# Another order of the work before the first scores, and query parts stacked by DMA

## The diff under test

In the new version pair 0 alone goes through output, normalization, query projection and `q_blk`, and the maxima of batch 0 begin after it. The output sums of pairs 1 to 7 are made one behind each of the maximum products 0 to 6. VectorE adds pairs 1 to 3 behind maximum 4 and pairs 4 to 7 behind maximum 8. GpSimd normalizes each of these two pieces with two wide operations where it had seven narrow ones. The matmuls with `wq3` and their copies are gone: ScalarE reads the query projection twice (rounded and full), GpSimd takes the difference, and SyncE stacks the three parts with 12 DMAs for each of three token ranges. The row of ones in `k_stack1` comes by DMA. The branches on the mask stand ahead of `q_blk` on VectorE and ahead of the work for pairs 1 to 7 on ScalarE. Some tiles are placed in another order.

```diff
-REST_UNITS = (11, 13, 15, 17, 18, 19)
+BIAS_ROW_UNIT = 8
+REST_INPUT_UNITS, REST_QUERY_UNITS = (11, 15), (13, 17)
+REST_SUM_UNITS = (4, 8)
...
-        q_f = sb("q_f", [3 * GR, NG, TOK], where=query)
+        q_f, q_lo = sb("q_f", [D, TOK], where=query), sb("q_lo", [D, TOK], F32R, query)
...
-        pieces = [range(1, HP + 1), range(HP + 1, NP)]
+        pieces = [range(1, HP), range(HP, NP)]
         piece_tokens = [slice(p.start * PT, p.stop * PT) for p in pieces]
+        query_tokens = [slice(0, PT)] + piece_tokens
...
+            def load_query_parts(i):
+                sp.wait_ge(sig["qa"], i + 1)
+                for n, part in enumerate((q_all, q_all, q_lo)):
+                    if n == 2:
+                        sp.wait_ge(sig["q_lo"], i + 1)
+                    for q in range(NG):
+                        sp.dma_start(q_parts[n * GR:(n + 1) * GR, q, query_tokens[i]].bitcast(F32),
+                                     part[q * GR:(q + 1) * GR, query_tokens[i]].bitcast(F32)).then_inc(q_in[i], 16)
...
             load_ctx(Batch(None, 2))
+            load_query_parts(0)
             wait(sp, sig["x1"], NP)
+            sp.wait_ge(sig["const"], 1)
+            sp.dma_start(k_stack[1][3 * GR:STK, :, :].bitcast(F32).rearrange("o g (a b) -> o (g a) b", b=CK),
+                         ones[0:1, 0:CK].unsqueeze(1).broadcast_to([1, NG * NC, CK])).then_inc(ones_in, 16)
             stack_keys(Batch(None, 1))
+            load_query_parts(1)
+            load_query_parts(2)
...
-                    pe.wait_ge(sig["ln_done"], 4)
+                    pe.wait_ge(sig["bias_all"], 1)
...
-            pe.wait_ge(sig["yg"], 4)
-            pe.wait_ge(sig["sq"], 2)
-            pe.wait_ge(k_f_done, 2 * NKB)
-            for j in range(1, NP):
-                o = st[0][0:PT, 1, (j - 1) * D:j * D] if j < HP else st[1][0:PT, 1, (j - HP) * D:(j - HP + 1) * D]
-                mamba_output(j, o, ms[0:PT, j:j + 1])
             pe.wait_ge(sig["xn"], NP + 1)
             pe.transpose(st[0][:, 0, 0:PT], xn2[:, 0, :], ident[0:PT, 0:PT]).then_inc(sig["u2_ps"], 1)
             pe.wait_ge(sig["u2"], 1)
             mm(st[0][:, 0, 128:128 + PT], wq_t, u2[:, 0:PT]).then_inc(sig["qa_ps"], 1)
-            for q in range(NG):
-                last = mm(st[1][0:3 * GR, 0, q * PT:(q + 1) * PT], wq3[:, q * 3 * GR:(q + 1) * 3 * GR], u2[:, 0:PT])
-            last.then_inc(sig["q_ps"], 1)
+            pe.wait_ge(flag_done, 1)
             pe.wait_ge(sig["bias"], 1)
-            pe.wait_ge(flag_done, 1)
-            mm(mx[0][0:PT, 0:D], ones[0:1, 0:PT], row_sb[:, DI:DI + D]).then_inc(sig["bias_row"], 1)
-            pe.wait_ge(sig["bias_all"], 1)
-            pe.wait_ge(sig["x1"], 1)
-            pe.wait_ge(sig["ln_done"], 2)
-            def rest_inputs():
-                pe.wait_ge(sig["q_f"], NG)
-                pe.wait_ge(sig["qa"], 1)
-                for i, piece in enumerate(pieces):
-                    pe.wait_ge(sig["xn"], NP + piece.stop)
-                    for j in piece:
-                        last = pe.transpose(st[i][:, 0, (j - piece.start) * PT:(j - piece.start + 1) * PT], xn2[:, j, :],
-                                            ident[0:PT, 0:PT])
-                    last.then_inc(sig["u2_ps"], 1)
-            def rest_queries():
-                for i, t in enumerate(piece_tokens):
-                    pe.wait_ge(sig["u2"], i + 2)
-                    mm(st[i][:, 1, 0:t.stop - t.start], wq_t, u2[:, t]).then_inc(sig["qa_ps"], 1)
-            def rest_parts(q):
-                for i, t in enumerate(piece_tokens):
-                    if q >= 2:
-                        pe.wait_ge(sig["q_f"], NG + 2 * (q - 2) + i + 1)
-                    elif q == 1:
-                        pe.wait_ge(sig["qa"], i + 2)
-                    mm(st[i][0:3 * GR, q % 2, 0:t.stop - t.start], wq3[:, q * 3 * GR:(q + 1) * 3 * GR], u2[:, t]) \
-                        .then_inc(sig["q_ps"], 1)
+            def rest_output(j):
+                if j == 1:
+                    pe.wait_ge(sig["yg"], 4)
+                if j == HP:
+                    pe.wait_ge(sig["sq"], 2)
+                i = j // HP
+                at = 384 + j if i == 0 else j
+                mamba_output(j, st[i][0:PT, 1, (j - pieces[i].start) * D:(j - pieces[i].start + 1) * D],
+                             st[i][0:PT, 1 - i, at:at + 1])
+            def output_bias_row():
+                pe.wait_ge(k_f_done, 2 * NKB)
+                mm(ms[0:PT, 0:D], ones[0:1, 0:PT], row_sb[:, DI:DI + D]).then_inc(sig["bias_row"], 1)
+            def rest_input(i):
+                piece = pieces[i]
+                pe.wait_ge(sig["xn_rest"], i + 1)
+                pe.wait_ge(sig["q_f"], 1)
+                for j in piece:
+                    last = pe.transpose(st[i][:, 0, (j - piece.start) * PT:(j - piece.start + 1) * PT], xn2[:, j, :],
+                                        ident[0:PT, 0:PT])
+                last.then_inc(sig["u2_ps"], 1)
+            def rest_query(i):
+                t = piece_tokens[i]
+                pe.wait_ge(sig["u2"], i + 2)
+                mm(st[i][:, 1, 0:t.stop - t.start], wq_t, u2[:, t]).then_inc(sig["qa_ps"], 1)
             for u in range(NU):
                 max_product(b0, u)
-                if u == REST_UNITS[0]:
-                    rest_inputs()
-                if u == REST_UNITS[1]:
-                    rest_queries()
-                if u in REST_UNITS[2:]:
-                    rest_parts(REST_UNITS.index(u) - 2)
+                if u < NP - 1:
+                    rest_output(u + 1)
+                if u == BIAS_ROW_UNIT:
+                    output_bias_row()
+                if u in REST_INPUT_UNITS:
+                    rest_input(REST_INPUT_UNITS.index(u))
+                if u in REST_QUERY_UNITS:
+                    rest_query(REST_QUERY_UNITS.index(u))
                 if u == FIRST_ROW_UNIT:
                     row_product(b0, 0)
+            pe.wait_ge(ones_in, 16)
             row_product(b0, 1)
...
-            dv.wait_ge(sig["qa"], 1)
-            dv.tensor_tensor(q_blk[0][:, :].rearrange("p (h q) -> p h q", h=H),
-                             bc(q_all[:, 0:S].bitcast(F32), [D, H, S], 1), bc(head_mask, [D, H, S], 2), ALU.mult) \
-                .then_inc(q_blk_done, 1)
-            def rest_sums():
-                dv.wait_ge(sig["o_ps"], NP)
-                dv.wait_ge(sig["rstd_done"], 4)
-                add_mamba(range(1, NP), lambda j: st[0][0:PT, 1, (j - 1) * D:j * D] if j < HP
-                          else st[1][0:PT, 1, (j - HP) * D:(j - HP + 1) * D])
-                stats_of(range(1, NP))
+            def first_queries():
+                dv.wait_ge(sig["qa"], 1)
+                dv.tensor_tensor(q_blk[0][:, :].rearrange("p (h q) -> p h q", h=H),
+                                 bc(q_all[:, 0:S].bitcast(F32), [D, H, S], 1), bc(head_mask, [D, H, S], 2), ALU.mult) \
+                    .then_inc(q_blk_done, 1)
+            def rest_sums(i):
+                piece = pieces[i]
+                dv.wait_ge(sig["o_ps"], piece.stop)
+                dv.wait_ge(sig["rstd_done"], 4 + 2 * i)
+                add_mamba(piece, lambda j: st[i][0:PT, 1, (j - piece.start) * D:(j - piece.start + 1) * D])
+                stats_of(piece)
...
+                dv.wait_ge(ld_p, PAIR_LOADS)
...
             def cross_attention(masked):
+                first_queries()
                 for u in range(NU):
                     read_max(Batch(None, 0), u, masked)
-                    if u == 4:
-                        rest_sums()
+                    if u in REST_SUM_UNITS:
+                        rest_sums(REST_SUM_UNITS.index(u))
                     if u == 4 * NKB:
                         negate_max(Batch(None, 0), 0, masked)
                 negate_max(Batch(None, 0), 1, masked)
                 pipeline(dv, lambda i: iteration(i, masked))
-            dv.wait_ge(ld_p, PAIR_LOADS)
             by_mask(dv, cross_attention)
...
-            for c in range(2):
+            def square(c):
                 ac.wait_ge(sig["yg"], 2 * c + 2)
                 ac.activation(sq[:, :, halves[c]], yg[:, :, halves[c]], ACT.Square).then_inc(sig["sq"], 1)
-                if c == 0:
-                    ac.wait_ge(sig["ss_ps"], 1)
-                    rstd_of(2, pv[0:PT, 256:257], 1.0 / DI, slice(0, 1))
-                    ac.wait_ge(sig["aggr"], NP + 1)
-                    rstd_of(3, mv[:, 0:1, 1], 1.0, slice(0, 1))
...
+            square(0)
+            ac.wait_ge(sig["ss_ps"], 1)
+            rstd_of(2, pv[0:PT, 256:257], 1.0 / DI, slice(0, 1))
+            ac.wait_ge(sig["aggr"], NP + 1)
+            rstd_of(3, mv[:, 0:1, 1], 1.0, slice(0, 1))
+            def take_queries_of(i, bank):
+                t = query_tokens[i]
+                ac.wait_ge(sig["qa_ps"], i + 1)
+                ac.activation(q_all[:, t], bank, ACT.Identity, bias=bq_s[:, NG:NG + 1], scale=SCALE).then_inc(sig["qa"], 1)
```

(168 more changed lines are left out.)

2 lines of the change are left out of this document (removed).

## The computation

```python
x = x + mamba2(layernorm(x), ...)                      # x: 16 batches x 56 tokens x 128
x = x + cross(layernorm(x), ctx, mask, ...)            # ctx: 16 x 1500 x 128, 16 heads of 8
x = x + ffn(layernorm(x), ...)                         # self attention, then top 2 of 8 experts

def mamba2(u, ...):
    ...
    yg = y * silu(z)                                   # 256 columns
    rms = rsqrt(mean(yg * yg, axis=-1) + 1e-05)
    return (yg * rms * norm_w) @ out_proj_w.T

def cross(q, k, mask, ...):
    Q = (q @ wq.T + bq)                                # 16 heads
    K = (k @ wk.T + bk); V = (k @ wv.T + bv)
    scores = where(mask == 0, -1e-9, Q @ K.T / sqrt(8))
    return softmax(scores) @ V @ wo.T + bo
```

## Where the time went without the edit

| | before |
|---|---|
| device time, median of 3 runs | 593.12 us (590.12 to 597.8) |
| the profiled execution: time, span | 598.88 us, 597.1 us |
| PE busy | 547.7 us (92%) |
| DVE / ACT / POOL busy | 378.7 / 336.4 / 240.0 us |
| mean granted TensorE clock | 0.942 of full |
| one maximum (DVE TENSOR_REDUCE, 128x500), mean | 678 ns |
| one product for it (PE MATMUL mx, 128x500), mean | 495 ns |
| one exponential (ACT ACTIVATE p, 125x896), mean | 918 ns |

### One profiled run, no edit

The page is one execution under the profiler, slowest core; times in us unless marked ns, Lnnn a source line. Parts: engine busy times, 40 slices in busy tenths (PEclk is TensorE's granted clock), DMA queues, the critical chain, the costliest instruction groups (busy, mean ns, idle before and its releaser), DMA issues.

```text
span 597.1 us, 15964 instructions
## 1 busy us (share of the span) xinstructions
PE 547.7 (92%) x6058; PEld 435.0 (73%) x6058; DVE 378.7 (63%) x761; ACT 336.4 (56%) x478; POOL 240.0 (40%) x201
## 2 busy tenths in 40 slices
PE   7888687989999999999999999999998888699996
PEld 6467345867778778778777777787786565599996
DVE  4961644656766766667667667667664677665654
ACT  1652246746667667666666666676665366535421
POOL 7492279534624525535436346246203215400000
PEclk8897567989999999999999999999998898799999
DMA  8344350173673764755745836737510030000001
GB/s 230 105 97 85 87 110 2 35 174 85 143 162 79 156 148 89 172 129 111 172 107 116 182 91 138 161 80 155 127 32 1 18 127 1 1 1 1 1 2 32
DMA packets 21791, 55.93 MB, mean 94 GB/s; under 512 B 6390, under 2 KB 14839, under 8 KB 21492
## 3 DMA queue, kind: packets, MB, share of 16 engines
q1 hardware_dynamic: 21748, 55.37, 39.9%
HBM read 18.03 MB, written 0.46 MB: 31 GB/s over the span
## 4 chain that ended last, share of the span: by engine, by line
PE 76%; DMA 7%; DVE 7%; ACT 5%; issue 3%; POOL 1%; SPq 0%; DVEq 0%; ACTq 0%; POOLq 0%
PE st L469 25%; PE ms L469 18%; PE mx L469 17%; PE pv L469 16%; DMA ctx<-in_ctx_t 7%; DVE part_max L1118 1%; POOL xn L1783 1%; DVE conv L1033 1%; DMA x_sb<-in_x 1%; DVE s_max L1204 1%; PE mx L848 1%; ACT q_f L1529 1%; DVE s_rel L1210 0%; DVE ffn L977 0%; DVE stats L967 0%
## 5 line engine op out<-in xcount | busy, mean ns | idle before, releaser
L1118 DVE TENSOR_REDUCE part_max<-mx 128x1 f32<-128x500 f32 x329 | 221.2, 678 | 118.4 <-PE mx L469 118.4
L1425 ACT ACTIVATE p<-st 125x896 f32<-125x896 f32 x192 | 176.0, 918 | 88.6 <-PE st L469 83.5
L469 PE MATMUL mx<-k_hi,q_blk 128*128 128x500 f32 x329 | 161.5, 495 | 1.5 <-ACT bias_b L1513 1.2
L469 PEld LDWEIGHTS st<-q_stack,k_stack 97*125 97x125 f32 x768 | 113.0, 192 | 18.8 <-issue 12.1
L469 PE MATMUL st<-q_stack,k_stack 97*125 97x224 f32 x768 | 120.0, 279 | 0.6 <-ACT q_stack L1418 0.6
L469 PE MATMUL pv<-p,v 125*32 125x112 f32 x3072 | 95.4, 265 | 1.4 <-ACT p L1425 1.4
L469 PEld LDWEIGHTS pv<-p,v 125*32 125x32 f32 x3072 | 71.5, 111 | 22.5 <-issue 18.0
L469 PEld LDWEIGHTS mx<-k_hi,q_blk 128*128 128x128 f32 x329 | 64.1, 196 | 28.3 <-DVE part_max L1118 18.1
L1717 POOL TENSOR_TENSOR k_hi<-k_f,ones 128x500 fp32r<-128x500 f32 x48 | 49.0, 1021 | 60.8 <-ACT k_f L1407 60.3
L1720 POOL TENSOR_TENSOR k_lo<-k_f,k_hi 128x500 fp32r<-128x500 f32 x48 | 60.4, 1257 | 3.8
L1764 POOL TENSOR_TENSOR u_col<-u_mask 128x112 f32<-128x112 f32 x16 | 6.8, 422 | 129.1 <-DVE u_mask L1157 124.6
(11 more groups left out here) (235 smaller groups left out, 656.1 us busy)
## 6 DMA issues: line engine op xcount, KB each, us to landing
k_stack<-k_hi SPq DMA_DIRECT2D x128, 187.5 KB, 4.5
ctx<-in_ctx_t SPq DMA_DIRECT2D x48, 250.0 KB, 2.7
k_stack<-k_lo SPq DMA_DIRECT2D x64, 187.5 KB, 4.9
w<-in_w SPq DMA_DIRECT2D x1, 2048.0 KB, 9.1
fw<-in_fw SPq DMA_DIRECT2D x1, 1029.0 KB, 13.2
xw<-in_xw SPq DMA_DIRECT2D x1, 516.0 KB, 3.9
mw<-in_mw SPq DMA_DIRECT2D x1, 450.5 KB, 5.2
x_sb<-in_x SPq DMA_DIRECT2D x1, 448.0 KB, 4.6
```

What stands on the lines that cost most here:

```text
L469: return pe.matmul(o, lhs, rhs, start=start, stop=stop, skip_group_check=True)
L1118: dv.tensor_reduce(part, scores, AX, ALU.max).then_inc(mx_read, 1)
L1425: ac.activation(split(p_sb[s % PB][:, :]), st[s % 2][0:CK, :, 0:HALF], ACT.Exp) \
```

## A guess before measuring

The prediction took the serial chain from the first normalized pair to the first scores as the bound, its savings coming off the end nearly one for one: 12 us there plus 1 us for ScalarE's branch, 593.1 - 13 = 580 us, range 574 to 587.

## Timing with the edit

The edit saved 1.6% of the run time.

| | before | new kernel |
|---|---|---|
| first comparison, median | 594.05 us (590.12 to 597.8, 4 runs) | 584.89 us (583.81 to 585.74, 4 runs) |
| second comparison, another job, median | 594.78 us (590.96 to 597.24, 7 runs) | 581.01 us (579.15 to 584.23, 4 runs) |
| profiled execution: time, span | 598.88, 597.1 us | 585.74, 583.9 us |
| PE, ACT, POOL busy | 547.7, 336.4, 240.0 us | 540.1, 329.3, 227.0 us |
| first scores (first PE st row on q_stack) | 94.55 us | 84.57 us |

The ratio is 0.9844 (95% interval 0.9803 to 0.9885) in the first comparison and 0.9776 (0.9713 to 0.9839) in the second. The kernel is faster, by 9.2 us and 13.8 us. The interval of the first comparison ends just short of a gain of 2%; the second has 2% inside it.

A forecast was written before the change was run, and what follows sets the result against it.

The forecast's parts named there:

- The queries of batch 0 start at 53 us, 9 us earlier: Ahead of batch 0's maxima: q_blk starts about 2.7 us behind 50.34 us, at 53 us instead of 62.11 us.
- Seven maxima with an output pair at 2.0 us each: Batch 0's first maxima: seven units cost 1.6 + 0.4 = 2.0 us each with the output sums, 14 us in all.
- Fourteen more maxima, additions, transposes and projections, 13.0 us: Before first scores: fourteen maxima at 0.68 us, 9.5 us; second sums stop them about 2.3 us; transposes and projections add 1.2 us.
- First scores at 82.5 us: End of the serial chain before batch 0's scores: first scores at 82.5 us instead of 94.55 us, 12 us earlier.
- ScalarE's branch leaves the path, 1 us more: Ahead of the first exponential: ScalarE's branch, seen as most of 2.50 us of issue, leaves the path, gaining 1 us.
- The small DMAs have slack: Behind batch 0's start: the 24 DMAs of later query parts and the one row DMA have slack until the second batch.
- If the clock rises, some 5 us more go: Between the denser products before first scores: if the clock rises to 2.4 GHz, some 5 us more go.

## Looking back

### Why the prediction was right on the whole, and which terms were off

The forecast was 580 us, with a range of 574 to 587; the measured medians were 584.9 us and, repeated, 581.0 us, against 594 to 595 us before. Direction and most terms of the sum held. The forecast gave 0.6 to a gain of over 2% and 0.36 to one within 2%: the first comparison, 1.6% (1.2 to 2.0), fell into the second class, and the repeat, 2.2% (1.6 to 2.9), leaves it open.

The main cause of the measured gain is not the new order but what else left the stretch ahead of the first scores. With the output sums of pairs 1 to 7 put back ahead of pair 0's query, and with them the wait for all squares ahead of the first sum, and all the rest of the change kept, the kernel took 581.31 us, the new kernel beside it 581.01 us and the kernel before 594.78 us: against the old order with its old wait, the new order is worth nothing, and the rest some 13 us. Of the rest, the query parts are the largest piece. In the kernel before, ScalarE's copies of them stand on the chain from 87.17 to 92.8 us, just ahead of the first scores. With them stacked by DMA and the branches, the narrow normalization and the block of sums as they were, the time from the first maximum read to the first scores fell from 28.7 to 21.2 us and the kernel took 582.97 us against 592.84 us. (That kernel also let the first sums begin on half of the squares, but its first maximum was read only 1.1 us sooner, counted from pair 0's addition.) VectorE's branch ahead of the first queries, and its wait for the last small loads put off until they are used, are worth 4 to 6 us in the new order: with both back in their places the first scores come 3.6 us later, and the kernel took 584.76 us (592.84 us for the kernel before beside it), the new one 581.01 us (594.78 us). With the sums ahead of the query and begun on half of the squares they are worth more: there the first maximum is read 9.5 us behind pair 0's addition in place of 16.3 us. The wide normalization shows no gain in the time (580.32 us with the narrow one). VectorE's block of additions split in two, and the transposes and projections split in two, were not tried alone.

Point by point:

- *The queries of batch 0 start at 53 us, 9 us earlier.* Right but for 0.9 us: 53.88 us. VectorE's input was there at 51.99 us; flag and branch held it for 1.89 us more, longer than reckoned: VectorE was idle for 3.78 us in all over it.
- *Seven maxima with an output pair at 2.0 us each.* 2.05 us, but with luck: 1.6 us were reckoned for the sums and 0.4 us for the maximum, and the chain has 1.42 and 0.63 us. The forecast took the half clock of the kernel before for granted; it did hold, 0.50 of full from 55 to 80 us.
- *Fourteen more maxima, additions, transposes and projections, 13.0 us.* Nearly: from the end of the last output pair at 69.7 us to the last row maximum at 83.3 us it was 13.6 us.
- *First scores at 82.5 us.* 84.57 us, in the repeat 83.56 us; the start, the units and the fourteen maxima each came out a little long. This and the next point are 3.1 of the 3.8 us by which the forecast of 13 us missed the 9.2 us of the first comparison.
- *ScalarE's branch leaves the path, 1 us more.* This step failed. The first exponential did come 1.2 us sooner behind the first scores, but batch 0 took 23.1 us before and 23.2 us after. The chain there runs over TensorE and the maxima, not over ScalarE; the 2.50 us for which ScalarE was idle ahead of its first exponential were no wait of the path.
- *The small DMAs have slack.* Right: the last query part is issued by 98.3 us, GpSimd stacks the queries of batch 1 at 102.7 us, and the wait for the context behind batch 0 is 4.02 us where it was 4.49 us.
- *If the clock rises, some 5 us more go.* It didn't rise by itself between these products. With 24 matmuls of ones in the gap ahead of them it stayed at 1.00 up to 65 us and the kernel took 575.85 us, 5.2 us less than the new kernel beside it: the size was right.

What the prediction didn't see is the price of the order. It added up the new chain item by item, and so came near the time, but it never asked which part of the change made the gain, nor what the moved sums had cost where they stood. TensorE waits for pair 0's normalization in any case. With the sums ahead of the query, begun as soon as half of the squares are there, they fill this wait at 0.84 us a pair and the kernel takes 573.1 us. In the new order TensorE has 2.17 us of work in the 8 us from 47 to 55 us, the granted clock falls from 1.00 to 0.50, and each pair costs 1.42 us. This is the loss that hides in the change: 6 to 8 us. The 573.1 us stand against 581.0 us for the new kernel, measured in another job, and against 580.3 us, measured beside them, for the new kernel with the narrow normalization. Taken from the kernel before beside each, the gains are 19.8 and 13.8 us. The clock is what makes the sums dear between the maxima: with the matmuls of ones in the gap, the sums stay between the maxima, a maximum with its pair takes 1.06 to 1.20 us, and the first scores come 29.1 us behind pair 0's addition, as with the sums ahead of the query (29.2 us; 35.7 to 36.6 us in the new kernel).

The granted clock in these rows has two levels, 1.00 (2.4 GHz) and 0.50 (1.2 GHz), and with all squares awaited ahead of the sums it fell behind an idle stretch too (3.1 us idle, 0.50 from 55 us on, 9.68 us for the seven pairs in place of 5.90). The Trainium skill, "TensorE: Matmul & The Clock Gate", section "HAM oscillation — how this bites in real kernels", describes the same pattern: waits between bursts of matmuls put the engine back to half its clock, and the next burst starts cold. By this rule of the Trainium skill, the gap here should halve the rate of what follows, and the traces agree: 1.42 against 0.73 us for the same eight matmuls.

### What to carry to other kernels

Before moving work out of the way of a critical item, ask what the engine does in the place it leaves: work that fills a wait costs little there. Here 5.9 us of sums delayed the queries by 1.4 to 2.0 us, and ran at nearly the full clock; between the maxima, behind the gap that they left, they took 9.9 us. They did not keep the clock up for the maxima, which ran at 0.50 in either place. When an idle gap ahead of a long half-clock stretch can't be filled with real work, a few matmuls of ones are a cheap test of what the clock costs. And when a change bundles several moves, undo each alone, in both orders where one sets the stage for another: here the new order, on which the prediction was built, was worth nothing, and the stacking of the query parts made most of the gain.

### What was not expected of the hardware

- The clock stayed at 0.50 for some 25 us in the new kernel, from 55 to 80 us, although PE shows 10.00 us of 10 busy from 60 to 70 us.
- In the kernel with the gap filled it held at 1.00 up to 65 us and was 0.60 from 65 to 70 us, where TensorE waits for VectorE's additions (2.87 us busy of 5).
- Reading a flag from memory and branching on it left VectorE idle for 3.78 us in the new kernel, 1.89 us of them after its input was there, and for 3.50 and 3.60 us in the two kernels where it stood behind the wait for the last small loads.
